# A recommendation tower with its transposed features laid out feature by feature

**Trace summary.** The page is one execution under the profiler, slowest core; times in us unless marked ns, Lnnn a source line. Parts: engine busy times, 40 slices in busy tenths (PEclk is TensorE's granted clock), DMA queues, the critical chain, the costliest instruction groups (busy, mean ns, idle before and its releaser), DMA issues.

```text
span 139.4 us, 3517 instructions
## 1 busy us (share of the span) xinstructions
PE 100.5 (72%) x1480; PEld 82.7 (59%) x1480; DVE 73.6 (53%) x132; ACT 50.0 (36%) x83; POOL 70.9 (51%) x73
## 2 busy tenths in 40 slices
PE   5902988529940995099924986689899599859894
PEld 5801745417820783077813865578698598759682
DVE  3092146627370936096904379997676657343111
ACT  4002163057803791379107471222043222243011
POOL 2877778787877978750068725787873000000000
PEclk9995599995999599856998699977999999999999
DMA  2546444444444444443999442125434132003200
GB/s 36 102 153 200 152 152 152 163 163 147 167 152 159 149 150 163 148 162 126 239 210 186 143 131 58 45 61 124 115 83 121 34 56 66 22 5 61 61 17 1
DMA packets 7986, 16.17 MB, mean 116 GB/s; under 512 B 2446, under 2 KB 4362, under 8 KB 7900
## 3 DMA queue, kind: packets, MB, share of 16 engines
q1 hardware_dynamic: 5860, 11.63, 28.0%
q0 software_dynamic: 2112, 4.33, 11.6%
HBM read 14.79 MB, written 1.16 MB: 114 GB/s over the span
## 4 chain that ended last, share of the span: by engine, by line
DMA 51%; PE 24%; DVE 14%; issue 5%; ACT 3%; SPq 1%; DVEq 0%
DMA table<-pick_tables 36%; DMA wanted<-pick_ids 12%; PE gram_ps L345 7%; PE h_ps L373 6%; DVE feat_t L499 4%; PE h_ps L386 4%; DVE table_lo L481 4%; PE transposed_ps L329 3%; ACT table_hi L589 3%; PE h_ps L363 3%; DMA gram_dram<-gram 2%; DVE gram L506 2%; DMA pairs<-gram_dram 2%; DVE feat_t L485 2%; DVE onehot L477 2%
## 5 line engine op out<-in xcount | busy, mean ns | idle before, releaser
L281 POOL DMA_INDIRECT rows<-tbl,ids_sb x66 | 70.1, 1063 | 34.4 <-issue 18.9
L294 PE MATMUL h_ps<-onehot,table_hi 125*128 125x512 f32 (+1 forms) x80 | 28.3, 487 | 26.9 <-ACT table_hi L589 21.3
L294 PEld LDWEIGHTS h_ps<-onehot,table_hi 125*128 125x128 f32 x80 | 17.9, 236 | 33.7 <-issue 22.4
L477 DVE TENSOR_SCALAR onehot<-wanted,row_number 125x512 fp32r (+2 forms) x62 | 24.9, 470 | 16.1 <-DMA wanted<-pick_ids 16.1
L589 ACT CAST table_hi<-table 125x1024 fp32r<-125x1024 f32 x10 | 10.5, 1046 | 44.2 <-DMA table<-pick_tables 44.2
L481 DVE TENSOR_TENSOR table_lo<-table,table_hi 125x1024 fp32r<-125x1024 f32 x10 | 12.2, 1224 | 25.1 <-ACT table_hi L589 25.1
L294 PE MATMUL h_ps<-onehot,table_lo 125*128 125x512 f32 (+1 forms) x80 | 24.1, 431 | 0.9 <-DVE table_lo L481 0.9
L294 PEld LDWEIGHTS h_ps<-onehot,table_lo 125*128 125x128 f32 x80 | 17.7, 227 | 5.7 <-DVE table_lo L481 1.4
L499 DVE COPY feat_t<-transposed_ps 128x512 f32<-128x512 f32 (+2 forms) x20 | 17.0, 898 | 1.1 <-PE transposed_ps L329 0.9
L345 PE MATMUL gram_ps<-feat_t 128*32 128x32 f32 x976 | 13.1, 204 | 5.1 <-issue 4.6
L614 ACT COPY gram<-gram_ps 27x432 f32<-27x432 f32 (+1 forms) x16 | 7.9, 493 | 23.1 <-PE gram_ps L345 23.0
(11 more groups left out here) (29 smaller groups left out, 47.9 us busy)
## 6 DMA issues: line engine op xcount, KB each, us to landing
table<-pick_tables SPq DMA_DIRECT2D x10, 500.0 KB
wanted<-pick_ids SPq DMA_DIRECT2D x4, 500.0 KB
rows<-tbl,ids_sb POOLq DMA_INDIRECT x66, 5.5
w_pairs_sb<-w_pairs SPq DMA_DIRECT2D x1, 702.0 KB
pairs<-gram_dram SPq DMA_DIRECT2D x12, 58.5 KB
w_dense_sb<-w_dense SPq DMA_DIRECT2D x1, 512.0 KB
w_sb<-w SPq DMA_DIRECT2D x1, 512.0 KB
wanted<-pick_ids SPq DMA_DIRECT2D x2, 250.0 KB
```

What stands on the lines that cost most here:

```text
L281: pool.indirect_dma_start(rows[t % 2][:, f, :], None, tables[f], bass.IndirectOffsetOnAxis(ap=ids_sb[:, t, f:f + 1], axis=0)).then_inc(gat ...
L294: last = nc.tensor.matmul(picked_ps[i][:, samples], part[i][:, c, :], onehot[i][:, c, samples], start=part is table_hi and c == 0, stop=pa ...
L477: dve.tensor_scalar(onehot[i][:, c, samples], wanted[:, bass.ds(k, 1), samples], row_number[:, c:c + 1], None, ALU.is_equal).then_inc(oneh ...
```

**Old kernel.**

| what | value |
|---|---|
| time, median of 3 runs | 142.2 us (141.02 to 144.54) |
| span of the profiled execution | 139.4 us |
| PE busy (matmul) | 100.5 us, 72% |
| VectorE busy | 73.6 us, 53% |
| ScalarE busy | 50.0 us, 36% |
| GpSimd busy | 70.9 us, 51% |
| copies of transposed features, L499 | 20, 17.0 us busy |
| gram products, L345, gram_ps | 976 records, 13.1 us busy |

**Computes.**

```python
e = stack([tbl_n[ids[:, n]] for n in range(26)], axis=1)       # 512 x 26 x 128
combined = concatenate([dense[:, None, :], e], axis=1)         # 512 x 27 x 128
interactions = einsum('bfd,bgd->bfg', combined, combined)
z = concatenate([dense, interactions[:, iu, ju]], axis=1)      # upper triangle, 351 pairs
h = concatenate([z, dense], axis=1)                            # 512 x 607
h = maximum(h @ W_top1 + b_top1, 0)                            # 512 wide
h = maximum(h @ W_top2 + b_top2, 0)                            # 256 wide
y = h @ W_top3
```

**Modification.** The two axes of `feat_t` after the partitions change places: before, the 32 features of one sample lay side by side (128 bytes), and now the 128 samples of one feature do (512 bytes). All that writes or reads `feat_t` follows; the number of instructions and of elements stays.

```diff
-        feat_t = [sb(f"feat_t{i}", [P, P, QUAD]) for i in range(2)]
+        feat_t = [sb(f"feat_t{i}", [P, QUAD, P]) for i in range(2)]
...
-                            feat_t[t % 2][:, sample, :], feat_t[t % 2][:, sample, :],
+                            feat_t[t % 2][:, :, sample], feat_t[t % 2][:, :, sample],
                             start=True, stop=True, tile_position=(0, QUAD * j))
...
             def place_columns(t, first=0, end=1 + NP):
-                dve.tensor_copy(feat_t[t % 2][:, :, NG + first:NG + end].rearrange("d s f -> d f s"),
+                dve.tensor_copy(feat_t[t % 2][:, NG + first:NG + end, :],
                                 columns_t[:, first:end, t * P:(t + 1) * P]).then_inc(columns_placed, 1)
...
-                dve.tensor_copy(feat_t[t % 2][:, :, NG - 1], shared_t[:, first:first + P]).then_inc(columns_placed, 1)
+                dve.tensor_copy(feat_t[t % 2][:, NG - 1, :], shared_t[:, first:first + P]).then_inc(columns_placed, 1)
...
-                dve.tensor_copy(feat_t[t % 2][:, :, features[0]:features[-1] + 1].rearrange("d s f -> d f s"),
+                dve.tensor_copy(feat_t[t % 2][:, features[0]:features[-1] + 1, :],
                                 transposed_ps[m % T_BANKS][:, 0:len(features), :]).then_inc(evacuated, 1)
...
-                dve.memset(feat_t[i][:, :, NF:QUAD], 0.0).then_inc(pads_zeroed, 1)
+                dve.memset(feat_t[i][:, NF:QUAD, :], 0.0).then_inc(pads_zeroed, 1)
```

**Effect.** New time over old: 1.075, so slower.

The changed kernel takes 153.48 us (median of 3 runs, 151.87 to 154.25) against 142.2 us before: a ratio of 1.075, with a 95% interval from 1.0625 to 1.087. It is slower by about 11 us. The profiled execution spans 151.5 us, before 139.4 us.

The account below looks back on a forecast made before the run. The prediction took the chain of waits to run through VectorE from 82.02 to 92.2 us, then TensorE to 124 us. It summed 142.2 - 3.0 for cheaper copies + 0.5 for spaced reads, about 139.6 us, between 136.5 and 151.

Parts of the forecast that it names:

- the copies get cheaper: VectorE's copies out of PSUM and placements, writing in runs: 0.34 us less per 512 elements, 0.83 us for 1280 instead of 1317 ns.
- those counted: On VectorE's chain of waits, 82.02 to 92.2 us: six copies of 512 elements, 2.0 us, and two large placements, 1.0 us.
- the two placements in the sum: Two large placements of picked columns on VectorE's chain between the copy pairs, counted as saving 1.0 us.
- this saves 3.0 us: Gain on VectorE's chain: 2.0 us from six copies and 1.0 us from two placements; 4 us later counted as nothing.
- spaced reads cost at most 0.5 us: Gram products on TensorE, both operands read every 512 bytes: reading at half the rate adds at most 0.5 us on the chain.
- a stretch at a granted clock of 0.59: Profile window before the change: 130 matmuls, nearly all gram products, took 1.80 us, 14 ns each, against 17 at 1.00.
- The other side that the prediction named: Strongest way to slower: spaced reads double the gram products' time, adding 9.6 us, near 149 us; slower by over 2%: 0.37.

**Why the prediction was wrong.**

The prediction was 139.6 us, within 136.5 to 151; the kernel takes 153.48 us.

In what follows a block is 64 of the 512 gram products, which the profile shows as 128 matmul records, two for each product; there are eight blocks. "Issue" is time in which an engine waited for nothing that the profile shows.

**That the copies get cheaper held, for all but one of those counted, where no spaced reads run beside them.** The estimates were 0.72 us for a copy of 512 elements and 0.83 us for a placement, the copy of 1280 picked elements from another tile. With the copies changed alone, and the products reading adjacent columns, they measured 0.684 and 0.815 us, from 1.059 and 1.317. One of the two placements in the sum, of 1152 elements, did not get cheaper: 1.34 us after 1.27. Why is not shown.

**That this saves 3.0 us was too much.** With the copies changed alone the kernel took 141.55 us, a ratio of 0.996 (0.988 to 1.005) to the kernel before. TensorE reached its third block of products 2.55 us earlier, but then waited in the fourth for "issue"; the spans of the profiled executions differ by 1.6 us.

**That spaced reads cost at most 0.5 us is the step that failed.** It was argued from a stretch at a granted clock of 0.59 in which the products were as quick as at 1.00: their pace was not the array's, so slower reads would find room. The first half of that is a sound reading in the main: a block took 1.61 us at a clock of 1.00, and the stretch at 0.59 was 1.80 us. The second half does not follow, because a pace that does not depend on the clock says nothing of how much slower the reads may become, and no row of the kernel before had a spaced read by TensorE. There is no such room: a block took 1.65 us with both operands adjacent, 2.59 with only the moving one 512 bytes apart, 2.61 with only the stationary one, and 3.9 to 4.0 with both.

**The main cause of the measured slowdown is these spaced reads:** a block of gram products that reads both operands 512 bytes apart takes 3.95 us instead of 1.65. With the reads changed alone, and tile and copies as before, the kernel took 155.76 us, a ratio of 1.088 (1.068 to 1.107) to the kernel before. The profiled spans bear it out. All gram products together keep TensorE busy for 31.1 us in the changed kernel and 13.3 us in the one with the copies changed alone, 17.8 us more; the 4.7 us in which the quick products waited for "issue" are gone, as the slow ones wait 0.0 us; and the first block begins 0.5 us later. That makes 13.6 us, and the spans differ by 151.5 - 137.8 = 13.7 us.

**The other side that the prediction named was the right one, and undersized.** It put a doubling of the products' time at 149 us, and doubled the 9.6 us that they held on the chain of waits. A block slows by 2.4 times (3.95 by 1.65), and all eight blocks slow: the products' busy time rises by 17.6 us, from 13.5 in the kernel before to 31.1.

**The slow copies are a companion, not the cause.** Beside products with both operands 512 bytes apart a copy took up to 3.69 us instead of 0.68, and the chain of waits of the changed kernel ran through four such pieces of 13.0 us together (3.69 + 2.91 + 3.13 + 3.26). With only a quarter of each copy done the products still took 3.9 us for a block and the kernel 151.22 us, and in the last blocks of the changed kernel the products took 29 ns for a record while VectorE did nothing for 3.99 us. From the first gram product to the last TensorE was idle for 0.5 of 50.5 us in the changed kernel, and for 0.1 of 49.8 with a quarter of each copy; where two engines are both busy, the chain may name the one that does not matter.

**The price of a step is not one and the same.** In the run with graded steps a block took 1.65 us at 8 bytes from one column to the next, 2.30 at 16, 2.78 at 32 and 4.16 at 128. The price on TensorE's side was not in any row of the kernel before, so its size could not be read there.

What sets the height of the price, and why it comes in stages, stays open: the runs show the times, not what lies behind them.

**What to carry to other kernels.**

A layout has a writer and a reader, and the gain of one side is to be set against the reads of the other: here 20 quicker copies stood against 512 products that each fetch 64 columns, 32 for either operand. Keep the columns of small matmuls adjacent, in one operand at least: here a single spaced operand cost 1 us for the products of 64 samples (2.6 us for 1.65), where two cost 2.3. About half of the cost of one vanished in waits that were there anyway: with the moving operand spaced the gram products kept TensorE busy for 7.3 us more (20.66 against 13.32), and the span grew by 3.3 us (141.1 against 137.8). That an engine's pace does not follow its clock shows only that the clock isn't its limit, not that its reads have room: here the products of 64 samples took 1.61 us at a granted clock of 1.00, at most 1.80 us at 0.59, and 3.95 us at 1.00 with spaced reads.

**What the runs showed of the hardware.**

- Spaced reads of both matmul operands hold other engines up: beside products that read 512 bytes apart, a copy of 512 elements by VectorE from PSUM took up to 3.69 us instead of 0.68, and a copy of 320 elements between tiles 3.78 us, where 1280 take 0.82 undisturbed. A sum of two weight tiles took 4.04 us instead of 0.69, and a copy of 128 elements by ScalarE 1.26 instead of 0.25. VectorE's gram copies, from 27 partitions, kept 0.60 us beside products at 512 bytes. With one operand spaced, or both by 64 bytes or less, the copies kept their time (0.68 us for 512 elements); beside products at 128 bytes a copy took 2.50 us, and a gram copy 1.85. What is held up seems to go by the addresses: with the reads changed alone, copies that write the lower 64 of every 128 bytes took 1.67 and 2.03 us beside products that read the lower 64, and 1.00 to 1.01 beside products that read the upper 64. No run varied that by itself. It happens without GpSimd too: in the changed kernel a copy at 116.82 us took 3.21 us, in a window from 110 to 120 us in which GpSimd ran no instruction (0.00 us, x0).
- The two operands' prices add up, and a little more: 0.95 us for either at 512 bytes, 2.3 us for both, on the 1.65 us of a block of 128 records with both adjacent.
- Waits for "issue" among the products come at the same places in both kernels with quick products: after 57 of the 128 records in the second block, and after 105 in the sixth, in the kernel before as in the one with the copies changed alone. At 31 ns for a record, in the changed kernel, they are gone (0.0 us of "issue" against 4.6 in the kernel before). So a product slowed by a little cost less than its own time: 3.3 us of span for 7.3 us more of TensorE's busy time, with the moving operand spaced. What these waits wait for was not shown. In the kernel before a packet of 16 KB on a queue of the kind "instruction" ran from 121.20 to 122.28 us, and a wait for "issue" in the last products from 121.51 to 123.63; no run tried whether the two belong together.
